# A DLRM interaction tower on one core: five of seven first-layer pieces as fp32r parts, one PSUM bank moved

## The edit

- Five of the seven first-layer pieces: VectorE writes the product to a PSUM bank `pair_ps`, ScalarE copies it to fp32r `pair_hi`, VectorE subtracts to get fp32r `pair_lo`, and PE does three fp32r matmuls (hi*hi, lo*hi, hi*lo) in place of one float32 matmul. The weights w0 of these pieces are split once at the start. The other two pieces stay float32.
- The bank `pair_ps` is taken from the rotation: four banks for y in place of five (the very last z2 uses `pair_ps`).
- x0 is transposed from the tripled rows `xa` (120 rows, every third column used) into `x1_ps` at slot 3 of the group before, not from its own 40-row load into `gram_ps` at slot 34. The 40-row load is gone.
- The first-layer matmuls stand at later slots; one term buffer of ScalarE's is given up (`NTERM`).
- The dense operand of the top layer and its weights are zeroed to 128 partitions (the matmul's own lines are changed to take them).

```diff
-YB = 5
+YB = 4
+SPLIT = 5
 PAIR_SLOTS = [2, 7, 9, 12, 17, 19, 22]
-P_SLOTS = [7, 12, 14, 17, 22, 24, 27]
+HI_SLOTS = [3, 8, 11, 13, 18]
+LO_SLOTS = [4, 9, 12, 14, 19]
+P_SLOTS = [9, 14, 16, 18, 23, 24, 27]
-X0T_TILE = 3
+X0T_SLOT = 3
...
             def first_layer(g, c):
-                if c == 0 and g > 0:
-                    pe.wait_ge(z0_ready, g)
-                pe.wait_ge(pairs_ready, g * NP + c + 1)
-                ins = nc.tensor.matmul(x1_ps[:, :], w0[:, c, :], pairs[:, c, :], start=c == 0, stop=c == NP - 1)
...
+                if c == 0:
+                    pe.wait_ge(x0t_ready, g + 1)
+                if c < SPLIT:
+                    pe.wait_ge(pair_hi_ready, g * SPLIT + c + 1)
+                    nc.tensor.matmul(x1_ps[:, :], w0_hi[:, c, :], pair_hi[:, c, :], start=c == 0, stop=False)
+                    nc.tensor.matmul(x1_ps[:, :], w0_lo[:, c, :], pair_hi[:, c, :], start=False, stop=False)
+                    pe.wait_ge(pair_lo_ready, g * SPLIT + c + 1)
+                    nc.tensor.matmul(x1_ps[:, :], w0_hi[:, c, :], pair_lo[:, c % 2, :], start=False,
+                                     stop=c == NP - 1).then_inc(first_made, 1)
+                else:
+                    pe.wait_ge(pairs_ready, g * NP + c + 1)
+                    nc.tensor.matmul(x1_ps[:, :], w0[:, c - SPLIT, :], pairs[:, c - SPLIT, :], start=c == 0,
+                                     stop=c == NP - 1).then_inc(first_made, 1)
...
-                    ins = nc.tensor.transpose(gram_ps[:, X0T_AT + j * M:X0T_AT + (j + 1) * M],
-                                              x[:, j * 128:(j + 1) * 128], ident[:, :])
+                    ins = nc.tensor.transpose(x1_ps[:, j * PR:(j + 1) * PR], xa[:, j * 128:(j + 1) * 128],
+                                              ident[:, :])
...
+            def round_pair(g, c):
+                act.wait_ge(pairs_ready, g * NP + c + 1)
+                nc.scalar.activation(pair_hi[:, c, :], pair_ps[0:PR, :], ACT.Copy).then_inc(pair_hi_ready, 1)
...
+            def low_pair(g, c):
+                if c > 1:
+                    dve.wait_ge(first_made, g * NP + c - 1)
+                elif g > 0:
+                    dve.wait_ge(first_made, (g - 1) * NP + SPLIT)
+                dve.wait_ge(pair_hi_ready, g * SPLIT + c + 1)
+                nc.vector.tensor_tensor(pair_lo[:, c % 2, :], pair_ps[0:PR, :], pair_hi[:, c, :].bitcast(f32),
+                                        ALU.subtract).then_inc(pair_lo_ready, 1)
```

More of the change, by code:

```diff
@@ L69 @@
 NA = KINDS.count("P") - 1
+NTERM = NA - 1
 def place(s):
@@ L77, in place @@
     n = KINDS[:c].count("P")
-    return 1 if n == 0 else NSUM + n - 1
-YB = 5
+    return 1 if n == 0 else NSUM + (n - 1) % NTERM
+YB = 4
+SPLIT = 5
 XA_SLOT = 1
 PAIR_SLOTS = [2, 7, 9, 12, 17, 19, 22]
-P_SLOTS = [7, 12, 14, 17, 22, 24, 27]
+HI_SLOTS = [3, 8, 11, 13, 18]
+LO_SLOTS = [4, 9, 12, 14, 19]
+P_SLOTS = [9, 14, 16, 18, 23, 24, 27]
 X1_SLOT_SCA, X1_SLOT_VEC, Z0_SLOT_VEC = 30, 34, 37
@@ L90 @@
 GRAM_AT = 4
-X0T_TILE = 3
-X0T_AT = TB * (M + 1)
+X0T_SLOT = 3
 LOOKUPS = [2, 4, 4]
-Z2_SLOT = 16
+Z2_SLOT = 17
 H1_SLOTS = [18, 19, 20, 21]
@@ L121 @@
 PLACE = {w: u for u, w in enumerate(MADE)}
+IN_TURN = [w for w in MADE if w != ("z2", NQ - 1, 0)]
+TURN = {w: u for u, w in enumerate(IN_TURN)}
 def by_vec(what):
@@ L151, in cin_tower @@
         k2_sb = sb("k2_sb", [O, M, O])
-        w0 = sb("w0", [PR, NP, O])
-        w1_sb, w1d_sb = sb("w1_sb", [O, 3, H1]), sb("w1d_sb", [F_DENSE, H1])
+        w0_hi, w0_lo = sb("w0_hi", [PR, SPLIT, O], f32r), sb("w0_lo", [PR, SPLIT, O], f32r)
+        w0 = sb("w0", [PR, NP - SPLIT, O])
+        w1_sb, w1d_sb = sb("w1_sb", [O, 3, H1]), sb("w1d_sb", [128, H1])
         w2_sb, w3_sb = sb("w2_sb", [128, H1 // 128, H2]), sb("w3_sb", [128, H2 // 128])
         b1_sb, b2_sb = sb("b1_sb", [128, H1 // 128]), sb("b2_sb", [128, H2 // 128])
-        dense_sb = sb("dense_sb", [F_DENSE, QB])
+        dense_sb = sb("dense_sb", [128, QB])
         mask = sb("mask", [128, TB])
-        ident = sb("ident", [M, M])
+        ident = sb("ident", [PR, PR])
         starts = sb("starts", [128, LM], i32)
@@ L162, in cin_tower @@
         rows = sb("rows", [128, 2, LM, D])
-        x = sb("x", [M, GN])
         xa = sb("xa", [PR, GN])
-        pairs = sb("pairs", [PR, NP, GN])
+        pair_hi, pair_lo = sb("pair_hi", [PR, SPLIT, GN], f32r), sb("pair_lo", [PR, 2, GN], f32r)
+        pairs = sb("pairs", [PR, NP - SPLIT, GN])
         x1_hi, x1_lo = sb("x1_hi", [O, 2, GN], f32r), sb("x1_lo", [O, 2, GN], f32r)
         x0t = sb("x0t", [128, 2, NT, M])
-        sums = sb("sums", [128, 2, NSUM + NA, MC * O])
+        sums = sb("sums", [128, 2, NSUM + NTERM, MC * O])
         x2 = sb("x2", [128, 2, O])
@@ L183, in cin_tower @@
         w0_raw = raw[0:PR, M * O:M * O + NP * O]
+        w0_swapped = raw[0:PR, (M + NP) * O:(M + 2 * NP) * O]
         y_ps = [bank(f"y_ps{i}") for i in range(YB)]
         xa_ps = bank("xa_ps")
+        pair_ps = bank("pair_ps")
         x1_ps = bank("x1_ps")
@@ L195, in cin_tower @@
         rows_stored = [sem(f"rows_stored{e}") for e in range(2)]
-        x_loaded, xa_loaded = sem("x_loaded"), sem("xa_loaded")
+        xa_loaded, zeroed = sem("xa_loaded"), sem("zeroed")
         rot_loaded = [sem(f"rot_loaded{c}") for c in range(NP)]
@@ L201, in cin_tower @@
                                                            sem("late_loaded"))
-        k1_hi_ready, k1_lo_ready, w0_ready = sem("k1_hi_ready"), sem("k1_lo_ready"), sem("w0_ready")
+        k1_hi_ready, k1_lo_ready = sem("k1_hi_ready"), sem("k1_lo_ready")
+        w0_added, w0_hi_ready, w0_lo_ready = sem("w0_added"), sem("w0_hi_ready"), sem("w0_lo_ready")
         blocks_zeroed, blocks_set = sem("blocks_zeroed"), sem("blocks_set")
@@ L207, in cin_tower @@
         pairs_ready = sem("pairs_ready")
-        x1_made = sem("x1_made")
+        pair_hi_ready, pair_lo_ready = sem("pair_hi_ready"), sem("pair_lo_ready")
+        first_made = sem("first_made")
         x1_hi_ready, x1_lo_ready, z0_ready = sem("x1_hi_ready"), sem("x1_lo_ready"), sem("z0_ready")
@@ L225, in bank_of @@
         def bank_of(what):
-            return y_ps[PLACE[what] % YB]
+            return y_ps[TURN[what] % YB] if what in TURN else pair_ps
         def wait_taken(engine, what):
@@ L243, in load_x0 @@
                 if g > 0:
-                    sp.wait_ge(x1_made, g)
+                    sp.wait_ge(first_made, g * NP)
                 sp.wait_ge(rows_stored[g % 2], dmas(g, STORES))
@@ L252, in load_x0 @@
                                       runtime_checks=r.runtime_checks)
[L253 to L256, removed]
+                    rot = pair_hi[:, c, :].bitcast(f32) if c < SPLIT else pairs[:, c - SPLIT, :]
+                    sp.dma_start(rot, windows).then_inc(rot_loaded[c], 16)
             def load_blocks(g):
@@ L278, in _ @@
             load_ids(1)
-            sp.dma_start(w0[:, :, :], k0_pairs).then_inc(w0_loaded, 16)
-            sp.dma_start(w0_raw, k0_swapped.rearrange("p c o -> p (c o)")).then_inc(w0_loaded, 16)
+            sp.dma_start(w0_raw, k0_pairs.rearrange("p c o -> p (c o)")).then_inc(w0_loaded, 16)
+            sp.dma_start(w0_swapped, k0_swapped.rearrange("p c o -> p (c o)")).then_inc(w0_loaded, 16)
+            sp.dma_start(k1_raw, k1_t).then_inc(k1_loaded, 16)
             sp.dma_start(mask[:, :], block_mask).then_inc(small_loaded, 16)
-            sp.dma_start(ident[:, :], identity).then_inc(small_loaded, 16)
-            sp.dma_start(k1_raw, k1_t).then_inc(k1_loaded, 16)
+            sp.wait_ge(zeroed, 3)
+            for r in range(RC):
+                at = slice(r * M, (r + 1) * M)
+                sp.dma_start(ident[at, at], identity).then_inc(small_loaded, 16)
             store_rows(0)
@@ L290, in _ @@
             sp.dma_start(w1_sb[:, :, :], w1_z).then_inc(late_loaded, 16)
-            sp.dma_start(w1d_sb[:, :], w1_dense).then_inc(late_loaded, 16)
+            sp.dma_start(w1d_sb[0:F_DENSE, :], w1_dense).then_inc(late_loaded, 16)
             sp.dma_start(w2_sb[:, :, :], w2).then_inc(late_loaded, 16)
@@ L295, in _ @@
             sp.dma_start(b2_sb[:, :], b2).then_inc(late_loaded, 16)
-            sp.dma_start(dense_sb[:, :], dense_t[:, 0:QB]).then_inc(dense_loaded, 16)
+            sp.dma_start(dense_sb[0:F_DENSE, :], dense_t[:, 0:QB]).then_inc(dense_loaded, 16)
             sp.wait_ge(blocks_set, 2)
@@ L310, in _ @@
                     wait_taken(sp, ("h1", g // QG - 1, NH1 - 1))
-                    sp.dma_start(dense_sb[:, :], dense_t[:, g // QG * QB:(g // QG + 1) * QB]
+                    sp.dma_start(dense_sb[0:F_DENSE, :], dense_t[:, g // QG * QB:(g // QG + 1) * QB]
                                  ).then_inc(dense_loaded, 16)
@@ L365, in _ @@
                              ).then_inc(blocks_zeroed, 1)
-            pool.wait_ge(small_loaded, 32)
+            pool.wait_ge(small_loaded, (1 + RC) * 16)
             pool.wait_ge(blocks_zeroed, 1)
```

(89 more changed lines are left out.)

## The program it belongs to

```python
# ids (1024, 40), forty tables of rows with 16 floats, k0 (128,40,40), k1 and k2 (128,128,40)
e = stack([tbl_m[ids[:, m]] for m in range(40)], axis=1)     # x0: (B=1024, M=40, D=16)
x, outputs = e, []
for k in (k0, k1, k2):
    x = einsum('bhd,bmd,ohm->bod', x, e, k)
    outputs.append(sum(x, axis=-1))                          # z0, z1, z2: (B, 128) each
h = concatenate(outputs + [dense_ctx], axis=1)               # (B, 400)
h = maximum(h @ W_top1 + b_top1, 0)                          # 512
h = maximum(h @ W_top2 + b_top2, 0)                          # 256
y = h @ W_top3                                               # (B, 1)
```

## The kernel as it stood

| | |
|---|---|
| profiled execution | 1348.84 us, span 1347.0 us, granted TensorE clock 0.996 |
| PE busy | 1307.6 us (97%) |
| VectorE (DVE) busy | 990.1 us (74%) |
| ScalarE (ACT) busy | 937.6 us (70%) |
| GpSimd (POOL) busy | 980.5 us (73%) |
| chain that ended last, by engine | PE 94%, POOL 2%, DMA queue 2%, DMA 1% |
| chain, first layer (PE L389) | 14% |
| first layer of group 0 on PE | from 28.18 us, the transposes behind it at 37.42 us |
| first wait of PE for the blocks, group 0 | ends at 67.31 us |
| transposes of x0 (L395), two of them 147.3 us apart | 404.6 us and 551.9 us, with 20 transposes (5 groups) |
| ScalarE, one 120x512 copy to PSUM (L527) | 695 ns |
| ScalarE, one 128x512 rounding out of PSUM (L521) | 615 ns |

### Profiler output for the unedited kernel

One profiled execution on the slowest core, in us unless ns is written; L12 is line 12 of the kernel. 1 busy time (PEld: TensorE's weight loads), 2 busy tenths in 40 slices (PEclk: granted clock), 3 DMA queues, 4 the chain that ended last, 5 costly groups with the idle time before them and its releaser, 6 DMA issues.

```text
span 1347.0 us, 19502 instructions
## 1 busy us (share of the span) xinstructions
PE 1307.6 (97%) x5200; PEld 961.7 (71%) x5200; DVE 990.1 (74%) x2466; ACT 937.6 (70%) x3330; POOL 980.5 (73%) x871
## 2 busy tenths in 40 slices
PE   1899999999999999999999999999999999999999
PEld 0577777777777777777777777777777777777777
DVE  2678888888538888888835888888872788888880
ACT  1577877777547787777726777777872778777781
POOL 7668888888628888888844888888882688888570
PEclk9999999999999999999999999999999999999999
DMA  6622222222211222222202222222220222222000
GB/s 170 192 70 70 70 70 63 56 52 54 60 38 36 69 70 70 70 70 70 70 3 69 58 48 54 58 68 70 70 70 5 66 71 70 70 67 52 22 4 1
DMA packets 136609, 83.72 MB, mean 62 GB/s; under 512 B 98545, under 2 KB 103729, under 8 KB 136242
## 3 DMA queue, kind: packets, MB, share of 16 engines
q1 hardware_dynamic: 126258, 79.83, 20.7%
q0 software_dynamic: 10240, 2.64, 2.3%
HBM read 75.85 MB, written 3.94 MB: 59 GB/s over the span
## 4 chain that ended last, share of the span: by engine, by line
PE 94%; POOL 2%; SPq 2%; DMA 1%; issue 1%; ACT 0%
PE y_ps L405 22%; PE y_ps L409 22%; PE y_ps L406 22%; PE x_ps L389 14%; PE y_ps L426 5%; PE gram_ps L418 5%; POOL rows L331 2%; PE y_ps L446 1%; PE gram_ps L395 1%; PE y_ps L434 1%; PE y_ps L437 1%; DMA blocks<-x0t 1%; PE y_ps L433 1%; PE y_ps L442 1%; SPq L265 1%
## 5 line engine op out<-in xcount | busy, mean ns | idle before, releaser
L547 ACT ACTIVATE sums<-y_ps,x0t 128x128 f32<-128x128 f32 x3072 | 865.0, 396 | 270.4 <-PE y_ps L409 270.4
L348 POOL TENSOR_TENSOR sums<-sums 128x512 f32<-128x512 f32 x512 | 662.0, 1293 | 271.2 <-ACT sums L547 252.3
L636 DVE SCALAR_TENSOR_TENSOR sums<-y_ps,x0t,sums 128x128 f32<-128x128 f32 x2048 | 576.3, 345 | 286.5 <-PE y_ps L409 285.5
L405 PE MATMUL y_ps<-k_hi,x_hi 128*128 128x512 f32 x1280 | 609.3, 476 | 0.4 <-ACT x_hi L521 0.4
L406 PE MATMUL y_ps<-k_lo,x_hi 128*128 128x512 f32 x1280 | 507.4, 396 | 0.0
L409 PE MATMUL y_ps<-k_hi,x_lo 128*128 128x512 f32 x1280 | 507.3, 396 | 0.0
L331 POOL DMA_INDIRECT rows<-in_tables,idx x320 | 310.2, 969 | 58.4 <-issue 52.4
L405 PEld LDWEIGHTS y_ps<-k_hi,x_hi 128*128 128x128 f32 x1280 | 241.2, 188 | 102.9 <-issue 52.1
L406 PEld LDWEIGHTS y_ps<-k_lo,x_hi 128*128 128x128 f32 x1280 | 241.9, 189 | 99.8 <-issue 51.7
L409 PEld LDWEIGHTS y_ps<-k_hi,x_lo 128*128 128x128 f32 x1280 | 241.1, 188 | 57.8 <-DVE x_lo L621 0.4
L389 PE MATMUL x_ps<-pairs,w 120*128 120x512 f32 x448 | 231.7, 600 | 30.9 <-DVE pairs L617 30.9
(11 more groups left out here) (34 smaller groups left out, 208.3 us busy)
## 6 DMA issues: line engine op xcount, KB each, us to landing
pairs<-x_rows SPq DMA_DIRECT2D x224, 240.0 KB
xa<-x_rows SPq DMA_DIRECT2D x32, 240.0 KB
rows<-in_tables,idx POOLq DMA_INDIRECT x320
blocks<-x0t SPq DMA_DIRECT2D x256, 10.0 KB
x_rows<-rows SPq DMA_DIRECT2D x192, 20.0 KB, 1.7
gram<-in_k_t SPq DMA_DIRECT2D x1, 2560.0 KB, 10.7
x<-x_rows SPq DMA_DIRECT2D x32, 80.0 KB
k_sb<-in_k_t SPq DMA_DIRECT2D x1, 2560.0 KB, 12.9
```

Source lines behind the costliest of these rows:

```text
L348: nc.gpsimd.tensor_tensor(sums[:, j % 2, 1], sums[:, j % 2, 1], sums[:, j % 2, place(s)], ALU.add).then_inc(terms_added, 1)
L405: nc.tensor.matmul(ps[:, :], x1_hi[:, g % 2, n], k1_hi[:, k], start=True, stop=False)
L547: ins = nc.scalar.activation(weighted[:, o], y[:, o], ACT.Copy, scale=x0t[:, g % 2, j, m:m + 1])
L636: ins = nc.vector.scalar_tensor_tensor(acc[:, o], y[:, o], x0t[:, g % 2, j, m:m + 1], acc[:, o], ALU.mult, ALU.add)
```

## Expected

PE was taken to bound the kernel, busy 97% of the span, at 36.8 us a group. From 1348.7 us, 18 saved over 31 groups and 1 added at the start gave about 1331 us, range 1321 to 1346.

## Measured

Change in run time: -0.59%.

The kernel after takes 1340.28 us (median of 6 runs, 1338.08 to 1340.98) against 1348.18 us of the kernel before on the same chips: a ratio of 0.9941, 95% interval 0.9928 to 0.9955, so 7.9 us faster.

The account below looks back on a forecast made before the run.

Parts of the forecast that it names:

- PE bounds the kernel, and a float32 piece of 0.86 us becomes three fp32r matmuls of 0.233 us: First layer on PE: each replaced piece saves 0.16 us, five in a group 0.8 us.
- the transposes cost 0.1 to 0.4 us a group more with three times the columns: Four x0 transposes on PE: about 0.48 us before, estimated 0.1 to 0.4 us more a group with wider input.
- PE's net saving: PE's list per group: shorter by 0.4 to 0.7 us, over 31 groups 12 to 22 us.
- five roundings of 0.6 us on ScalarE and five subtractions of 0.68 us on VectorE: Off PE's path, per group: 3 us more on ScalarE's 29, 3.4 us more on VectorE's 31 of 36.8.
- the sum for the first two tiles: VectorE's work in a group's first two tiles: 9.1 to 10 us against 9 to 9.6 us of PE.
- four banks cover VectorE's lateness, so there is little or no wait: First two tiles: VectorE runs a microsecond or so late; four banks cover about two, so little or no PE wait.
- The way to a slower kernel: First two tiles: late hand-offs stop PE 1 us or more a group, 32 us and more, about 1363 us; slower: 0.10.
- the start costs 1 us: Kernel start: first layer ends some 3.5 us later, mostly hidden by PE's wait for blocks until 67.3 us; 1 us added.
- The rival: Follow-up without subtractions: VectorE late everywhere from hand-offs, so all late slots go, group 35.9 us, about 1317 us; no chance given.

## Looking back

### Why the direction was right and the size wrong

The prediction was 1331 us, about 18 us faster; the kernel became 7.9 us faster (1340.28 against 1348.18 us), inside the range given (1321 to 1346) but under half of the gain. That it is right about the direction is luck: the saving that it counted on did not come, and a part of the change that it gave no price brought most of the gain.

**Main cause.** The saving of the fp32r pieces is given back, in every plain group, as waits for one of the four rotating banks. PE's list became about 0.85 us shorter a group, and of the 40 slots of a group the slots 0, 1, 3, 21 and 23 start 0.83 us late together, so the group takes 36.75 us where it took 36.77. With four banks slot 1 writes the bank that slot 37 of the group before had, slot 3 that of slot 39, and both are emptied by VectorE. Most of the 7.9 us comes from padding the dense operand: padding alone, in the old kernel, took the time from 1347.4 to 1341.6 us. A part is the clock: the two profiled executions are 10.1 us apart, and 3.4 of them are two stretches in which the kernel before was granted 0.5 of the clock and the kernel after was not.

- **Step: PE bounds the kernel, and a float32 piece of 0.86 us becomes three fp32r matmuls of 0.233 us.** Right. The piece takes 0.70 us after, and 5 x 0.16 = 0.8 us a group are saved on PE.
- **Step: the transposes cost 0.1 to 0.4 us a group more with three times the columns.** Wrong in sign, and small. The Gram matmul, the four transposes and the next matmul took 1.35 us before (551.04 to 552.39), of which 0.55 are the Gram and 0.23 the matmul: 0.57 us for transposes. After, from 519.36 to the second matmul at 520.01 less 0.23: 0.42 us. The prediction had taken 0.48 us for the old ones. So PE's net saving, put at 0.4 to 0.7 us a group, measured 0.85 (the 0.8 and 0.15 would make 0.95; where the other 0.1 goes stays open).
- **Step: five roundings of 0.6 us on ScalarE and five subtractions of 0.68 us on VectorE.** Right: 628 and 683 ns. But the sum for the first two tiles is short: by the prediction's own figures, six products and subtractions beside 4.4 and 2.0 us make 10.5 us and not 10, further above PE's 9 to 9.6.
- **Step: four banks cover VectorE's lateness, so there is little or no wait.** This is the step that failed; the wait was put at about 0 and measured 0.83 us a group, 22 us over the 27 plain groups. The two kinds of wait have different causes.
  - Slots 0, 1 and 3 (0.57 us): four banks, with the transposes gone from slot 34. At the end of a group VectorE runs the sum of a tile (2.0 us) and the low part of x1 back to back, and the row sum z0 behind slot 37, and so ends slots 37 and 39 late. With five banks PE needed those banks one slot later. The old kernel with four banks alone had 0.33 us of wait, all on slot 0 (11 us slower, 1358.4 us); with four banks and the transposes moved early it had 0.13, 0.24 and 0.23 us on slots 0, 1 and 3 (1365.5 us). Those transposes (0.57 us of PE) had been the stretch of PE's work in which VectorE caught up: with four banks alone it freed the two banks only 0.40 and 0.17 us ahead of need. The prediction had looked at the first two tiles, where the new work is, and not at the last, where the old cover went.
  - Slots 21 and 23 (0.26 us): the products, roundings and subtractions, with four banks. With VectorE's five subtractions left out both were on time, the group took 36.50 us and the kernel 1332.7 us, and slots 0, 1 and 3 stayed as late.
  - With a fifth bank given back (the kept factor in SBUF), slots 0, 1 and 3 were on time and the kernel took 1331.6 us, though its products got slower. The same kernel with four banks took 1377.7 us. This move of the factor is not free of side effects, so it shows where the bank counts, not its price in the kernel after.
- **The way to a slower kernel: the hand-offs make VectorE and ScalarE late in the first two tiles, and PE stands still 1 us or more a group, for 1363 us.** In size it came near, 0.83 us, which breaks even with the pieces. As a mechanism it holds for 0.26 us only, behind the second tile; the other 0.57 us have a cause that it did not name.
- **Step: the start costs 1 us.** Too low by about half. Slot 0 of group 0 came 5.9 us later, and PE's wait for the blocks hid most of it, as forecast; but that wait ended 2.2 us later too (at 69.52 us, 67.31 before). Group 1 began only 0.2 us later because the kernel before lost 1.7 us there to a granted clock of 0.5; at an equal clock it is 1.9 us.
- **Not in the sum: the top layers.** The change to the dense operand was read as no work for PE. The dense float32 matmul with 16 rows cost its place 1.68 us from the first to the fourth h1 matmul against 1.29 with 128 rows, 1.54 us for each of the three groups with top layers and 0.65 in the last round: 5.3 us, and 5.7 measured with padding alone. The rest of the 2.70 us that a group with top layers gained is 1.16 us. There too PE's list is 0.85 us shorter and slots 0, 1 and 3 are 0.57 us late; slots 21 and 23 are not. And PE starts the third layer 0.88 us sooner: it stood idle 0.96 us for the last Gram copy ahead of it before, and 0.07 after. The third layer's later slot alone does not explain that, since with the same slot and five banks PE still waited 0.86 us or more. What does was not run apart.

The rival, that the fp32r hand-offs load VectorE so that it is late everywhere, is refused for slots 0, 1 and 3 by the run without subtractions and by the old kernel with four banks and early transposes, and holds for slots 21 and 23. What the new first layer takes with four banks and the transposes left at their late slot was not tried, since the four wide transposes fill most of a bank and x1 is still held then; nor was a fifth bank with the factor left in PSUM.

### What to carry to other kernels

When a change takes a buffer from a rotation, look for the place where its consumer is latest, which may be far from where the change adds work, and ask what PE work there gives the consumer time; work moved away from such a place is paid for even though PE's list is no longer. A free bank is judged by when the weight load behind it can start, so look at the waits of the loads, not of the matmuls, and at starts, not at the busy share: both kernels show PE at 97%. A matmul with few rows amid ones with 128 is worth a look, since zero padding cost nothing that was seen here and gave more than all of the first layer did. And before two profiles are compared stretch by stretch, the granted clock of each stretch is worth a look: here it was 3.4 us of a difference of 10.1.

### What the runs showed of the hardware

- The load of a slot's first weights normally begins with the third matmul of the slot before, and 0.05 us after VectorE's end where it waits for VectorE (553.62 to 553.67). How late the load is sets what the slot loses, by medians over the plain groups: a load 0.15 us late made the slot 0.02 us late (slot 21 of the kernel after), 0.24 made 0.11 (slot 0), 0.36 made 0.23 (slots 1 and 3), and 0.45 made 0.33 (slot 0 of the old kernel with four banks). So the first 0.13 us or so were free, and the rest was paid in full.
- A 16-row float32 matmul between 128-row ones was 0.39 us dearer in place than a 128-row one (1.68 against 1.29 us over the stretch), with its own load shorter per instruction (182 ns against 190). The float32 transposes behaved alike: four of 40 rows by 40 columns took 0.57 us, four of 120 by 120 only 0.42. A 120-row fp32r matmul between 128-row ones cost nothing extra (0.23 us). The Trainium skill, page "TensorE: Matmul & The Clock Gate", section "LDWEIGHTS (loading the stationary operand)", says that a load's time depends on its columns and not on its rows; the durations of the loads nearly agree, the price in place does not.
- A VectorE product with both inputs in SBUF took 700 ns as a median, as with one input in PSUM, but up to 2466 ns with four banks and 1417 with five. All that took over 750 ns (31 and 63 of 160) ran in part beside an add of GpSimd in SBUF; with one input in PSUM all 160 stayed between 677 and 704 ns, though some ran beside such adds too. The Trainium skill, page "SBUF — State Buffer", section "SBUF: two separate sides", says that a VectorE instruction with two SBUF inputs and a GpSimd one that reads SBUF lock a shared port pair for whole instructions; these durations agree with that. The overlap was not varied in a run.
